# Three fewer half additions a batch on GpSimd in a decoder block with a selective scan

## Chip, cores and metric

One NeuronCore of one Trainium2 chip runs the whole program. The metric is device time in microseconds of one execution; the time before is the median of three runs.

## What is computed

The reference is one decoder layer on x of 8 batches x 112 rows x 512 columns: a normalised selective state-space block, then cross-attention on a context of 375 rows, then a feed-forward block with quantised weights, each added to its input. The change lies in the first block. Cut to what matters here:

```python
def step(h, inp):                       # 112 steps in time, d = 1024 channels, n = 16 states
    dt_t, B_t, C_t, x_t = inp
    dA = jnp.exp(dt_t[..., None] * A)
    h = dA * h + (dt_t * x_t)[..., None] * B_t[:, None, :]
    y = jnp.einsum('bdn,bn->bd', h, C_t)
    return (h, y)
...
y = y + conv_out * d_param
y = y * jax.nn.silu(gate)
return y @ W_out + b_out
```

The sum over the 16 states n in the einsum is what the change redistributes: products of states and C are added in pairs on GpSimd, or not, and TensorE sums what is left.

## The kernel before

The scan stage takes the 8 batches one after the other, on all engines at once. A batch is cut into 16 **units** (UNITS, numbered k = 0 to 15): a unit is 2 tiles of 128 channels by 4 states by 112 steps, 128 partitions x 896 elements. Four units in a row (UPC) make a group, which covers the 16 states of 2 channel tiles. One unit goes through the engines so:

- ScalarE, `decays` (L1131): 8 exponentials give dA of the unit. A ring of 4 buffers (RA) holds it.
- VectorE, `inputs`: at the first unit of a group `step_inputs` (L1395) multiplies dt by conv, both in SBUF, into `dtx`, which lies in PSUM with u. Then L1408 multiplies dtx by B into u.
- VectorE, `scan` (L1417): one scan instruction gives the states h of the unit, in a ring of 8 buffers (RH).
- GpSimd, `outputs` (L1013): multiplies h by C in place. If k is in `halved` (HALVED), a second instruction (L1017) adds the upper two of the four states to the lower two.
- TensorE, `sum_states` (L1256): adds the states into a PSUM bank by matmuls with the identity, one matmul for each state left: two for a halved unit, four for another. Each matmul has two records in the trace.
- VectorE, `gated` (L1436): after each group multiplies the sum by the gate.

Each engine runs a loop over 16 slots a batch. The tuple LAGS says how many slots behind the batch's start an engine takes a unit up: decays 2, inputs 3, scan 4, GpSimd's product 4, TensorE's sum 6, gating 9. The table SLOTS places what prepares the next batch between the units: projections and taps on TensorE (L1200, L1217, L1230, L1242), their evictions and functions on ScalarE (`keep_hidden` L1055, `keep_mixed` L1064, `silus` L1071 and L1077, `keep_xp` L1084 and L1086, `keep_z` L1095, `exp_of` L1101 to L1107, `ln_of` L1112), and on VectorE the three steps of softplus: `softplus_sum` L1372 in slot 14 (z and e, both in SBUF), `softplus_lost` L1379 in slot 15, `softplus` L1386 in slot 1. `softplus_sum` waits for `exp_done`, which ScalarE's L1103 gives. TensorE's output projection of the batch before (L1267) stands in slots 13 and 14 and waits for the first half of `keep_z`; VectorE's `residual` (L1444) in slot 15 waits for it.

Every engine keeps its program order; semaphores join them. On GpSimd `after_shared` puts some products behind VectorE work: the product of a unit k with (k + 2) divisible by 4 waits for the next group's dtx (L1006), those of units 9, 10 and 12 for the three softplus steps (L1001 to L1003). The additions have no such wait. So in program order the addition of unit 1 stands ahead of the wait for dtx of group 1, that of unit 5 ahead of dtx of group 2, and that of unit 8 ahead of the wait for `softplus_sum`. Before the change units 9, 10, 12 and 14 are not halved. In the last batch VectorE takes the products of units 13 and 15 itself (TAKEN).

Of the kernel before, what the change touches and what calls it, by code (L numbers as in the profile page):

```python
# [32 lines left out]

    kh=2, raw=5, silu=8, kx=10, el=12, ln=15,

    halved=(0, 1, 2, 3, 4, 5, 6, 7, 8, 11, 13, 15),

    wq=(0, 1, 2, 3))

# [1483 lines left out]
```

How the kernel before makes its waits and increments, by code:

```python
    def due(eng, s, value):  # L64
        if not isinstance(value, int) or value > 0:
            eng.wait_ge(s, value)
# [20 lines left out]
    def ffn_moments(dve, first, n):  # L88
        for b in range(first, first + n):
            dve.wait_ge(stats2_done, b + 1)
            dve.sem_inc(st2_seen, 1)
            nc.vector.bn_aggr(fmv[:, b, :], stats2[:, b, :]).then_inc(fmv_done, 1)
# [1 line left out]
    def ffn_rstd(act, first, n, calls):  # L95
        act.wait_ge(fmv_done, first + n)
        nc.scalar.activation(flnv[:, first:first + n], fmv[:, first:first + n, 1:2].rearrange("p b o -> p (b o)"), ACT.Ln,
                             bias=feps[0:L, :]).then_inc(fln_done, 1)
        act.wait_ge(fln_done, calls)
        nc.scalar.activation(frstd[:, first:first + n], flnv[:, first:first + n], ACT.Exp, scale=-0.5).then_inc(frs_ready, 1)
# [124 lines left out]
        def factors(dve, i, b, src, dq):  # L226
            mx, q = amax[:, i:i + 1], qs[:, i:i + 1]
            nc.vector.tensor_reduce(mx, src, AX_X, ALU.max, apply_absolute_value=True).then_inc(amax_done[i], 1)
            dve.wait_ge(amax_done[i], b + 1)
            nc.vector.tensor_scalar(mx, mx, Q_EPS, 1.0 / QMAX, ALU.max, ALU.mult).then_inc(step_done[i], 1)
            dve.wait_ge(step_done[i], b + 1)
            nc.vector.reciprocal(q, mx).then_inc(qs_ready[i], 1)
            nc.vector.tensor_tensor(dq, mx, wscale[0:L, i:i + 1], ALU.mult).then_inc(dq_ready[i], 1)
# [19 lines left out]
        def act_up(act, b, p):  # L254
            act.wait_ge(x_step, 2 * b + 2)
            due(act, xqT_psum, b)
```

## Time and profile before

| what | before |
|---|---|
| median of 3 runs | 839.84 us (838.78 to 841.5) |
| profiled execution, its own time | 841.2 us |
| its span, first to last instruction | 839.4 us |
| mean granted TensorE clock | 0.937 |
| busy: TensorE, VectorE, ScalarE, GpSimd | 86%, 74%, 72%, 45% of the span |
| scan stage, in the trace | from about 55 us to 527 us, 56.5 us a batch in batches 1 to 6 |
| L1417, scans | 128, 2008 ns each |
| L1017, half additions on GpSimd | 94, 1133 ns each |

Shares over the whole span mix three blocks with different limits; what the change is worth is read in the scan stage, engine by engine. A row of a timeline gives the start in us, the duration in us, the engine, the line and operation, what it writes and reads with the shape, and in square brackets the idle time of that engine before it with what ended it. PE is TensorE, DVE VectorE, ACT ScalarE, POOL GpSimd.

### The profile page before, as it was taken

How to read it: one execution, taken by the hardware profiler on the slowest of the kernel's cores; microseconds unless marked ns; L12 is line 12 of the kernel's file. 1: busy time of each engine (PE TensorE's matmuls, PEld its weight loads, DVE VectorE, ACT ScalarE, POOL GpSimd, SP SyncE). 2: the span in 40 equal slices, each digit the busy share in tenths (PEclk: the TensorE clock that was granted, in tenths of full speed). 3: DMA queues.
4: the chain of work that ended last, by engine and by line, in shares of the span. 5: the costliest groups of instructions: out<-in, count | busy, mean ns of one | idle time of the engine just before them, and what ended most of it. 6: DMA issues, size and time to landing. Idle time of an engine off the chain costs nothing. (4 is left out here: it accounts for less than half of the span.)

```text
span 839.4 us, 13736 instructions
## 1 busy us (share of the span) xinstructions
PE 719.4 (86%) x4716; PEld 599.2 (71%) x4716; DVE 623.8 (74%) x683; ACT 602.4 (72%) x1611; POOL 378.7 (45%) x234
## 2 busy tenths in 40 slices
PE   5959599898997998989986678796999999986996
PEld 5949489597795996976964446684898888764553
DVE  4248799999999999999999997313344454366983
ACT  2388999999999999999999772455333332158782
POOL 0406769789789798797896983000000000000000
PEclk9969989999999999999998568998999999998998
DMA  8540200201102002002025200791110000000101
GB/s 289 173 165 2 89 1 2 100 13 44 68 0 88 22 0 89 22 12 99 0 89 182 89 1 22 230 316 73 48 49 30 19 36 38 1 1 0 34 23 33
DMA packets 18500, 54.31 MB, mean 65 GB/s; under 512 B 2449, under 2 KB 3473, under 8 KB 16914
## 3 DMA queue, kind: packets, MB, share of 16 engines
q1 hardware_dynamic: 18450, 53.72, 19.1%
q8 instruction: 23, 0.38, 0.2%
q14 instruction: 27, 0.22, 0.1%
HBM read 48.32 MB, written 5.39 MB: 64 GB/s over the span
## 5 line engine op out<-in xcount | busy, mean ns | idle before, releaser
L1013 POOL TENSOR_TENSOR h<-h,bc 128x896 f32<-128x896 f32 x126 | 263.5, 2091 | 105.1 <-DVE h L1417 64.9
L1131 ACT ACTIVATE dA<-dt,a_neg 128x111 f32<-128x111 f32 x1024 | 293.6, 377 | 11.6 <-DVE h L1417 11.1
L1417 DVE TENSOR_TENSOR_SCAN h<-dA,u 128x896 f32<-128x896 f32 x128 | 257.0, 2008 | 7.0 <-ACT dA L1131 7.0
L1256 PE MATMUL yb<-h,ident 128*128 128x224 f32 x640 | 156.4, 389 | 37.9 <-POOL h L1017 17.2
L1256 PEld LDWEIGHTS yb<-h,ident 128*128 128x128 f32 x640 | 125.9, 208 | 61.1 <-POOL h L1017 20.7
L1408 DVE TENSOR_TENSOR u<-u,bc 128x896 f32<-128x896 f32 x128 | 140.4, 1098 | 8.3 <-PE pre L1193 3.4
L1200 PE MATMUL pre<-hT,w_in 128*128 (+1 forms) x1024 | 121.0, 279 | 1.5 <-ACT z L1064 1.1
L1200 PEld LDWEIGHTS pre<-hT,w_in 128*128 128x128 f32 x1024 | 120.8, 196 | 1.8 <-ACT z L1064 1.3
L1017 POOL TENSOR_TENSOR h<-h 128x448 f32<-128x448 f32 x94 | 106.5, 1133 | 7.4
L1267 PE MATMUL pre<-w_out,ym 128*112 128x512 f32 x128 | 64.0, 646 | 5.2 <-ACT z L1095 5.2
L1217 PE MATMUL pre<-hid,diag 128*128 128x112 f32 x512 | 59.7, 275 | 2.5 <-ACT hid L1055 2.5
L1217 PEld LDWEIGHTS pre<-hid,diag 128*128 128x128 f32 x512 | 58.9, 192 | 3.9 <-ACT hid L1055 3.9
L1267 PEld LDWEIGHTS pre<-w_out,ym 128*112 128x112 f32 x128 | 24.2, 194 | 35.8 <-issue 29.9
L1230 PE MATMUL pre<-conv,w_x 128*128 128x112 f32 (+1 forms) x256 | 29.2, 269 | 6.6 <-ACT gate L1077 6.6
L675 PE MATMUL ob<-zT,wvT 128*128 128x112 f32 x256 | 34.7, 280 | 0.0
L1230 PEld LDWEIGHTS pre<-conv,w_x 128*128 128x128 f32 (+1 forms) x256 | 26.7, 151 | 9.7 <-issue 8.9
L739 PE MATMUL probb<-w2T,hqT 128*112 128x512 bf16 x128 | 31.0, 398 | 2.5 <-ACT hqT L434 2.5
L675 PEld LDWEIGHTS ob<-zT,wvT 128*128 128x128 f32 x256 | 32.0, 196 | 0.0
L611 PE MATMUL kb<-hxT,hT 128*128 128x112 f32 x256 | 30.5, 278 | 0.7 <-DVE hxT L490 0.7
L283 PE MATMUL kb<-w1T,xqT 128*112 128x512 bf16 x128 | 30.5, 393 | 0.2 <-ACT xqT L261 0.2
L703 PE MATMUL probb<-woT,oT 128*112 128x512 f32 x64 | 29.7, 607 | 0.5 <-DVE oT L513 0.5
L611 PE MATMUL kb<-qT,w_in 128*128 128x112 f32 x256 | 30.1, 276 | 0.0
(169 smaller groups left out, 965.5 us busy)
## 6 DMA issues: line engine op xcount, KB each, us to landing
bc<-bc_dram SPq DMA_DIRECT2D x8, 1792.0 KB, 6.5
raw<-in_L_ffn_w_dram SPq DMA_DIRECT2D x2, 4096.0 KB, 28.6
w_in<-in_L_attn_W_in_dram SPq DMA_DIRECT2D x8, 512.0 KB, 7.9
hT<-in_ctx_dram SPq DMA_DIRECT2D x4, 750.0 KB
kv<-in_ctx_dram SPq DMA_DIRECT2D x4, 750.0 KB
w_out<-in_L_attn_W_out_dram SPq DMA_DIRECT2D x1, 2048.0 KB, 15.7
x_dram<-x SPq DMA_DIRECT2D x8, 224.0 KB, 2.3
xa<-x_dram SPq DMA_DIRECT2D x8, 224.0 KB, 7.8
```

The source lines that it names most:

```text
L611: i = nc.tensor.matmul(dst[:, m * L:(m + 1) * L], w[:, k, m * P:(m + 1) * P], src[:, k, :], start=(k == 0), stop=(k == KD - 1))
L675: i = nc.tensor.matmul(ob[:, m * L:(m + 1) * L], wvT[:, k, m * P:(m + 1) * P], zT[:, k, :], start=False, stop=(k == KD - 1))
L1013: i = nc.gpsimd.tensor_tensor(states, states, of_states(bc[p], 1, k), ALU.mult)
L1017: i = nc.gpsimd.tensor_tensor(states[:, :, 0:NU // 2, :], states[:, :, 0:NU // 2, :], states[:, :, NU // 2:NU, :], ALU.add)
L1131: i = nc.scalar.activation(dA[:, k % RA, (c * NU + n) * L + 1:(c * NU + n + 1) * L], dt[p][:, ct, 1:L], ACT.Exp, scale=a_neg[:, ct, state: ...
L1200: i = nc.tensor.matmul(dst[:, c * L:(c + 1) * L], w_in[:, k, (first + c) * P:(first + c + 1) * P], turned(b, k), start=(k == 0), stop=(k = ...
L1217: i = nc.tensor.matmul((pre1, pre0)[half][:, c * L:(c + 1) * L], diag[:, k, 4 * half + c, :], hid[:, 4 * half + c, k:k + L], start=(k == 0 ...
L1230: i = nc.tensor.matmul(pre1[0:m, lo:lo + L], w_x[:, c, first:first + m], conv[p][:, c, :], start=(c == 0), stop=(c == CT - 1))
L1256: i = nc.tensor.matmul(yb[g % 2][:, 0:NC * L].rearrange("p (c t) -> p c t", c=NC), ident[:, :], h[:, k % RH, :, n, :], start=False, skip_g ...
L1267: i = nc.tensor.matmul(pre0[0:L, :], y[p][:, c, :], w_out[:, c, :], start=(c == 0), stop=(c == CT - 1))
L1408: nc.vector.tensor_tensor(u[:, k % RU, 0:NC * NU * L].rearrange("p (c n t) -> p c n t", c=NC, n=NU), dtx.unsqueeze(2).broadcast_to([P, NC, ...
L1417: nc.vector.tensor_tensor_scan(states, dA[:, k % RA, :], u[:, k % RU, 0:NC * NU * L], 0.0, ALU.mult, ALU.add).then_inc(scan_done, 1)
```

## The change

Units 1, 5 and 8 leave the tuple `halved`. GpSimd then does only the product for them, and TensorE sums four states of each, where it summed two. The counts on which the engines wait follow from the tuple. Nothing else is touched.

```diff
-    halved=(0, 1, 2, 3, 4, 5, 6, 7, 8, 11, 13, 15),
+    halved=(0, 2, 3, 4, 6, 7, 11, 13, 15),
```

## Rows read from the trace of the kernel before

**Rows 1.** Page: VectorE's busy tenths in 40 slices of the span.
```profile
DVE  4248799999999999999999997313344454366983
```

**Rows 2.** Windows of batches 1 and 3: us, PE, PEld, DVE, ACT, POOL busy, PEclk.
```profile
121.30:177.80 56.50, 51.36 (x342) 44.52 (x341) 55.84 (x46) 56.12 (x177) 46.80 (x29) 1.00 0.12 42
...
234.30:290.80 56.50, 51.67 (x337) 44.51 (x337) 55.84 (x46) 55.15 (x175) 46.80 (x29) 0.97 0.12 41
```

**Rows 3.** Timeline of VectorE in batch 3.
```profile
247.58 0.88 DVE L1395 TENSOR_TENSOR u<-dt,conv 128x224 f32<-128x224 f32 x1
...
260.87 0.97 DVE L1395 TENSOR_TENSOR u<-dt,conv 128x224 f32<-128x224 f32 x1
...
271.22 1.47 DVE L1372 SCALAR_TENSOR_TENSOR z<-z,hid 128x896 f32<-128x896 f32 x1
...
276.52 0.39 DVE L1395 TENSOR_TENSOR u<-dt,conv 128x224 f32<-128x224 f32 x1
```

**Rows 4.** Timeline of GpSimd in batch 3.
```profile
247.06 1.13 POOL L1017 TENSOR_TENSOR h<-h 128x448 f32<-128x448 f32 x1
248.53 2.09 POOL L1013 TENSOR_TENSOR h<-h,bc 128x896 f32<-128x896 f32 x1 [0.34 <-DVE u L1395]
...
270.60 1.14 POOL L1017 TENSOR_TENSOR h<-h 128x448 f32<-128x448 f32 x1
```

**Rows 5.** Line L1395: ns min/median/max, first and last start.
```profile
L1395 DVE TENSOR_TENSOR u<-dt,conv x32: 373/672/1359, 55.0 to 499.9; 128x224 f32<-128x224 f32 x32
```

**Rows 6.** Timelines of ScalarE and VectorE about softplus in batches 0, 1, 2 and 6.
```profile
102.68 1.09 DVE L1372 SCALAR_TENSOR_TENSOR z<-z,hid 128x896 f32<-128x896 f32 x1 [2.94 <-ACT hid L1103]
...
157.02 0.96 ACT L1103 ACTIVATE hid<-hid 128x896 f32<-128x896 f32 x1
...
158.21 1.48 DVE L1372 SCALAR_TENSOR_TENSOR z<-z,hid 128x896 f32<-128x896 f32 x1
...
212.58 0.95 ACT L1103 ACTIVATE hid<-hid 128x896 f32<-128x896 f32 x1
...
438.57 0.95 ACT L1103 ACTIVATE hid<-hid 128x896 f32<-128x896 f32 x1
...
440.69 1.49 DVE L1372 SCALAR_TENSOR_TENSOR z<-z,hid 128x896 f32<-128x896 f32 x1
```

**Rows 7.** ScalarE's waits, 121.3 to 210 us and 210 to 440 us.
```profile
ACT z L1064 <- PE pre L1217: 0.3, 2, 0.2
...
ACT gate L1077 <- DVE ym L1436: 2.7, 4, 0.7
ACT dA L1131 <- DVE h L1417: 1.4, 6, 0.3
```

**Rows 8.** Timeline of TensorE in batches 0 and 2.
```profile
122.26 3.83 PE L1217 MATMUL pre<-hid,diag 128*128 128x112 f32 x32 [0.28 <-ACT hid L1055]
...
195.74 1.69 PE L1256 MATMUL yb<-h,ident 128*128 128x224 f32 x8
197.69 3.66 PE L1230 MATMUL pre<-conv,w_x 128*128 128x112 f32 x32 [0.25 <-ACT gate L1077]
...
207.07 0.94 PE L1256 MATMUL yb<-h,ident 128*128 128x224 f32 x4
...
230.65 1.78 PE L1256 MATMUL yb<-h,ident 128*128 128x224 f32 x8 [0.41 <-POOL h L1013]
```

**Rows 9.** The same timeline: first output half in batches 2 and 3; taps of batch 2.
```profile
210.67 3.69 PE L1267 MATMUL pre<-w_out,ym 128*112 128x512 f32 x8 [0.85 <-ACT z L1095]
...
233.13 1.37 PE L1217 MATMUL pre<-hid,diag 128*128 128x112 f32 x10 [0.70 <-ACT hid L1055]
...
267.25 5.38 PE L1267 MATMUL pre<-w_out,ym 128*112 128x512 f32 x8 [0.95 <-ACT z L1095]
```

**Rows 10.** Timeline of VectorE in batch 7.
```profile
473.36 0.85 DVE L1395 TENSOR_TENSOR u<-dt,conv 128x224 f32<-128x224 f32 x1
...
486.64 0.84 DVE L1395 TENSOR_TENSOR u<-dt,conv 128x224 f32<-128x224 f32 x1
...
502.17 0.69 DVE L1444 TENSOR_TENSOR x<-pre,x 112x512 f32<-112x512 f32 x1 [0.77 <-PE pre L1267]
```

## Prediction

> **What bounds the kernel now.** I read the busy shares in slices first, to find the stage; then the windows of single batches, for the engine with the least idle time; then the timelines of VectorE and GpSimd side by side; and last the waits and timelines of ScalarE and TensorE, to see who is next once VectorE gets faster. VectorE is at nine tenths from about 105 to 500 us [rows 1], and in one batch of 56.50 us it is busy 55.84 [rows 2]: the small rest lies between instructions. It is the bound of batches 1 to 6. But ScalarE is busy 55.15 to 56.12 us of the same 56.50, and TensorE 51.4 to 51.7. That is the point to see here: three engines are within a few per cent of each other, so VectorE's gain is capped soon.
>
> Part of VectorE's time is waiting that the trace books as work. The product dtx (L1395) takes 0.39 us at 276.52 and 0.88 and 0.97 at 247.58 and 260.87 [rows 3], with the same shape; over 32 of them the spread is 373 to 1359 ns [rows 5]. GpSimd's addition that starts at 247.06 ends at 248.19 [rows 4], and dtx ends at 248.46, 0.27 later. So an operation with both inputs in SBUF that meets an addition finishes a fixed time after it. `softplus_sum` at 271.22 does the same: the addition ends at 271.74 and it takes 1.47, against 1.09 in batch 0 where it met none [rows 4, 6].
>
> The Trainium skill ("SBUF — State Buffer", Who interferes with whom) says that a VectorE instruction with two SBUF inputs and a GpSimd instruction that reads SBUF share an exclusive port, and the later one blocks fully. Taken literally, the whole 0.39 us would follow the addition and the first dtx would take 0.61 + 0.39 = 1.00 us. The trace has 0.88, so part of the operation's fixed time runs beside the addition; by the page's rule the relief would be 0.61 there instead of 0.49, and I use the rows.
>
> **The change, part by part.**
>
> *VectorE.* Per batch the additions of units 1, 5 and 8 no longer meet dtx of group 1, dtx of group 2 and `softplus_sum`: 0.88 - 0.39 = 0.49, 0.97 - 0.39 = 0.58, and about 1.48 - 1.08 = 0.40, together 1.47 us a batch. The products of these units still run there, but the one before dtx ends 0.5 us ahead of it, and the product behind waits for it: its wait of 0.34 is ended by dtx [rows 4]. VectorE alone would then need 56.50 - 1.47 = 55.03 us a batch.
>
> *GpSimd.* Loses 24 additions of 1.13 us. It idles already, so nothing is gained by itself.
>
> *TensorE.* Three units a batch have two more matmuls, four more records: eight records take 1.69 us and four 0.94 [rows 8], so 0.75 us for each unit, 2.25 a batch, 18 in all. For units 1 and 5 in steady state there is cover: behind unit 1 TensorE waits 0.25 us for ScalarE's gate [rows 8], and before the output projection, behind unit 5, it waits 0.85 for `keep_z` [rows 9]; what is not covered at the first place falls into later waits of the same stretch. Unit 8 is followed by a long run up to the taps (L1217). In batch 2 two waits stand in that run, 0.41 for GpSimd and 0.70 for ScalarE's eviction [rows 8, 9]: 1.11 against 0.75, so it is covered with 0.36 to spare. In batch 0 the cover is 0.28 [rows 8], so the taps come 0.75 - 0.28 = 0.47 us later. Their eviction on ScalarE already waits about 0.15 us for TensorE in batches 1 and 2 [rows 7], so ScalarE is 0.47 us later from there on. I take the waits of batch 2 as typical because there TensorE's clock was undisturbed.
>
> *ScalarE, who is late next.* `softplus_sum` needs L1103. In batch 0 VectorE waits 2.94 us for it [rows 6], so what the change saves ahead of that is lost. In batch 1 L1103 ends at 157.98 and VectorE starts at 158.21, a slack of 0.23 [rows 6]; VectorE now comes 0.49 + 0.58 = 1.07 earlier and waits. From here ScalarE sets the pace. What is its own period? It ran free twice: from the end at 102.65, where VectorE started at once, to 157.98 it took 55.33 us, and from 157.02 to 212.58 55.56 [rows 6]. I take their mean, 55.45. From 212.58 to 438.57 the four periods are 56.50 each [rows 6], because there ScalarE waited for VectorE: 2.7 us for the gating and 1.4 for scans in that stretch [rows 7]; these go when VectorE is no longer late. Busy time of 55.15 [rows 2] bounds the period below, 55.56 above.
>
> *The sum.* L1103 of batch 1 ends at 157.98 + 0.47 = 158.45. Five periods of 55.45 give 435.70 for that of batch 6; `softplus_sum` follows at 435.74 instead of 440.69: 4.95 gained. Its own shortening adds 0.40. In batch 7 there is no preparation for a next batch and VectorE leads again. Its dtx of group 1 goes from 0.85 to 0.39, 0.46 gained; that of group 2 would give 0.45, but behind it `residual` waits 0.77 us for TensorE's projection [rows 10], so I count nothing for it. Sum 4.95 + 0.40 + 0.46 = 5.8 us. The stages behind depend on the end of this one and are unchanged. The profiled execution took 841.2 us with a span of 839.4, 1.4 above the median of 839.84: it would come to 835.4, and the median to 839.84 - 5.8 = 834.0.
>
> Bounds: with ScalarE at 55.15 the five periods give 1.5 us more, with 55.56 they give 0.55 less; the 0.45 and up to 0.77 more in batch 7 if TensorE is quicker there. That is 831.3 to 834.6, against 834.0 for the value taken.
>
> **The rivals.**
>
> *A. VectorE stays the bound throughout.* Then 6 x 1.47 + 0.46 + 0.45 = 9.7 us go, and the time is 830.1. For it: ScalarE's waits for scans [rows 7] show that its exponentials run as far ahead of them as the ring allows. Against it: the slack of 0.23 us in batch 1 [rows 6], and a ScalarE that is busy longer than 55.03.
>
> *B. TensorE's clock drops stay on the path.* In batch 3 the first output half takes 5.38 us, in batch 2 3.69 [rows 9], because the granted clock fell to 1.2 GHz from 2.4 after a stretch of short waits; the batch's mean clock is 0.97 against 1.00 [rows 2]. Before the change this is hidden by ScalarE's waits for VectorE. With the waits gone, a drop of 1.69 less 0.36 to spare costs 1.33 us of ScalarE's period. Two such batches cost 2.7: 836.7. Four would cost 5.3: 839.3. Against it: TensorE now has 2.25 us more work in a period that is 1 us shorter, and the added sums fill just these waits. The Trainium skill ("TensorE: Matmul & The Clock Gate", A second HAM failure mode) says that small idle gaps between groups of matmuls are enough to make the clock swing; if that rules here, this rival holds.
>
> *C. Slower: TensorE becomes the bound by such drops.* Place: the run from `keep_z` to the taps, in every batch. If both output halves run at 1.2 GHz, TensorE loses 2 x 1.69 - 0.36 = 3.0 us a batch, five times 15.1, less the 5.8: 849.1. It decides against the change from a loss of 5.8 / 5 = 1.2 us a batch upwards. For it: 18 us of matmuls are new on an engine busy over 90% of a batch. Against it: the drops come after idle stretches, and there are fewer.
>
> *D. The operations stay long.* If VectorE's wait came from the products as well, dtx would only meet another instruction: 839.8. Against it: dtx ends with the addition each time, 0.27 us behind it, and the product that follows is ordered behind dtx by a wait [rows 3, 4].
>
> **How the numbers follow.** Forecast 0.63, A 0.08, B 0.14 (half of it within 0.3%), C 0.07, D 0.08. A measurement of this kernel can tell about 0.3%, 2.5 us, from no change. Faster: 0.63 + 0.08 + 0.07 = 0.78; the same: 0.07 + 0.08 = 0.15; slower: C, 0.07. The range takes in A at 830.1 at its lower end, the forecast with its bounds, and B with two to three drops at its upper, 838.0.
>
> **What would show it.** After the change dtx should take 0.39 us in groups 1 and 2 and stay as it is in group 0, where the addition of unit 13 remains; `softplus_sum` about 1.08. VectorE should show a new wait before `softplus_sum` for L1103, 0.3 to 0.9 us a batch, and the period should be 55.3 to 55.6 us. ScalarE's waits for the gating and the scans should be gone. TensorE's busy time should be up by about 2.2 us a batch at a clock of 1.00. If the period is near 55.0 with no such wait, A was right; if ScalarE waits over 1 us before L1064 for TensorE, B or C; if dtx is still long, D.

## The result, and the profile after

The changed kernel took 830.37 us (median of 4 runs, 829.66 to 831.03) against 840.67 for the kernel before (median of 4, 838.78 to 841.86): ratio 0.9879, interval 0.9857 to 0.9902, some 10.3 us faster. The forecast was 834.0 in a range of 830.0 to 838.0. The profiled execution took 830.27 us with a span of 828.4. The kernel before scatters between two groups: of 14 executions run beside e10 below, six took 833.1 to 836.1 us at a mean granted clock of 0.948 to 0.953 and eight 839.4 to 845.0 at 0.935 to 0.939, and the traced one, 841.2 at 0.937, is of the upper group. The sign and the order of the steps came as forecast; the size did not, and the sections below work out how much of the difference belongs to the change.

VectorE's timeline in batch 3, to be read beside [rows 3]:

```profile
245.49 0.38 DVE L1395 TENSOR_TENSOR u<-dt,conv 128x224 f32<-128x224 f32 x1
...
258.29 0.38 DVE L1395 TENSOR_TENSOR u<-dt,conv 128x224 f32<-128x224 f32 x1
...
268.37 1.09 DVE L1372 SCALAR_TENSOR_TENSOR z<-z,hid 128x896 f32<-128x896 f32 x1 [0.25 <-ACT hid L1103]
...
273.29 0.40 DVE L1395 TENSOR_TENSOR u<-dt,conv 128x224 f32<-128x224 f32 x1
```

The two long products of dt and conv are at 0.38 us, `softplus_sum` at 1.09, and in front of it stands a wait that was not there before, for ScalarE's exponential. GpSimd in the same stretch:

```profile
255.72 2.09 POOL L1013 TENSOR_TENSOR h<-h,bc 128x896 f32<-128x896 f32 x1
258.74 2.09 POOL L1013 TENSOR_TENSOR h<-h,bc 128x896 f32<-128x896 f32 x1 [0.93 <-DVE u L1395]
```

The product of unit 5 ends at 257.81, 0.48 ahead of dtx, and the next one waits for dtx, so nothing is met. Windows of batches 3 and 7, columns as in [rows 2]:

```profile
232.20:287.56 55.36, 52.13 (x348) 46.48 (x348) 54.45 (x45) 54.97 (x174) 43.44 (x26) 1.00 0.11 42
...
453.66:517.80 64.14, 45.96 (x159) 31.50 (x158) 58.26 (x50) 39.03 (x132) 42.91 (x25) 0.86 0.13 47
```

The period is 55.36 us where it was 56.50. ScalarE (fourth busy time) has 54.97 of it, VectorE 54.45: the engine with no time left has changed. The mean clock is 1.00 where it was 0.97 in batch 3. The waits of VectorE and ScalarE from 120 to 450 us (us in sum, times, the longest) tell the same:

```profile
DVE z L1372 <- ACT hid L1103: 2.2, 6, 0.9
...
ACT z L1064 <- PE pre L1217: 1.1, 6, 0.2
```

ScalarE's 4.1 us of waits for VectorE [rows 7] are gone, only the 0.18 us a batch for TensorE's taps is left. At the end of the stage, VectorE in batch 7, beside [rows 10]:

```profile
466.75 0.37 DVE L1395 TENSOR_TENSOR u<-dt,conv 128x224 f32<-128x224 f32 x1
...
479.54 0.38 DVE L1395 TENSOR_TENSOR u<-dt,conv 128x224 f32<-128x224 f32 x1
...
493.76 0.68 DVE L1444 TENSOR_TENSOR x<-pre,x 112x512 f32<-112x512 f32 x1
```

`residual` has no wait any more. A table of the stage for the kernels that keep `softplus_sum` in slot 14 (e8 and e11, which move it, stand further below), worked out from start and end times in the timelines: from `softplus_sum` (L1372) of batch 0 to that of batch 6; from there to the residual inside batch 7; from that to the end of the last residual; and the rest of the span behind it (us).

| kernel | L1372, batch 0 to 6 | to residual in batch 7 | to the last residual | behind |
|---|---|---|---|---|
| before | 338.02 | 61.48 | 25.37 | 311.87 |
| the change | 332.19 | 59.30 | 24.09 | 310.58 |
| the change again (e10) | 332.08 | 59.30 | 24.05 | 310.54 |
| units 1, 5 (e1) | 331.98 | 59.59 | 25.53 | 312.04 |
| unit 8 (e2) | 336.06 | 60.22 | 24.32 | 311.89 |
| 1, 5, 8, 13 (e3) | 336.79 | 59.01 | 25.47 | 309.86 |
| 7, 11, 15 (e4) | 337.58 | 62.03 | 24.33 | 312.13 |
| batch 7 alone (e5) | 338.05 | 59.65 | 24.13 | 310.69 |
| all but batch 7 (e6) | 332.09 | 60.63 | 22.73 | 310.67 |
| other order (e7) | 335.56 | 61.40 | 24.32 | 311.72 |
| less ScalarE work (e9) | 329.57 | 59.27 | 25.35 | 312.18 |

Of the 11.0 us between the two spans, 5.83 lie in the first column and 2.18 in the second. The first follows what is done to a kernel: e5, the old kernel in batches 0 to 6, repeats the one before within 0.03 us, and e6 and e10, the changed one there, repeat the change within 0.11. The second is made up of `softplus_sum`, the two dtx and the wait of the residual. The 1.28 and 1.29 of the last two columns can't be put down to the change: those columns move by up to 2.8 us between kernels, in both directions. The last 0.40 lie ahead of the first column.

### The profile page after: what moved, and what is told of

It reads as the page before. It is cut to its first block and busy times, and to the rows that moved or that the text cites. A ratio compares the mean times of both kernels' runs of the same rounds, so it can differ in the third digit from the quotient of the medians.

```text
span 828.4 us, 13886 instructions
## 1 busy us (share of the span) xinstructions
PE 718.3 (87%) x4812; PEld 608.4 (73%) x4812; DVE 613.2 (74%) x683; ACT 601.6 (73%) x1611; POOL 351.9 (42%) x210
## 5 line engine op out<-in xcount | busy, mean ns | idle before, releaser
L1256 PE MATMUL yb<-h,ident 128*128 128x224 f32 x736 | 165.7, 372 | 30.6 <-POOL h L1017 14.4
L1256 PEld LDWEIGHTS yb<-h,ident 128*128 128x128 f32 x736 | 140.9, 200 | 48.5 <-issue 15.9
L1017 POOL TENSOR_TENSOR h<-h 128x448 f32<-128x448 f32 x70 | 79.4, 1135 | 5.5
L1267 PE MATMUL pre<-w_out,ym 128*112 128x512 f32 x128 | 58.3, 597 | 8.1 <-ACT z L1095 7.2
L1267 PEld LDWEIGHTS pre<-w_out,ym 128*112 128x112 f32 x128 | 22.0, 177 | 34.8 <-issue 28.4
L611 PEld LDWEIGHTS kb<-hxT,hT 128*128 128x128 f32 x256 | 29.2, 192 | 1.2 <-DVE hxT L490 0.9
```

Source lines behind the costliest of these rows:

```text
L611: i = nc.tensor.matmul(dst[:, m * L:(m + 1) * L], w[:, k, m * P:(m + 1) * P], src[:, k, :], start=(k == 0), stop=(k == KD - 1))
L1017: i = nc.gpsimd.tensor_tensor(states[:, :, 0:NU // 2, :], states[:, :, 0:NU // 2, :], states[:, :, NU // 2:NU, :], ALU.add)
L1256: i = nc.tensor.matmul(yb[g % 2][:, 0:NC * L].rearrange("p (c t) -> p c t", c=NC), ident[:, :], h[:, k % RH, :, n, :], start=False, skip_g ...
L1267: i = nc.tensor.matmul(pre0[0:L, :], y[p][:, c, :], w_out[:, c, :], start=(c == 0), stop=(c == CT - 1))
```

## The experiments

Labels are those of the table. The times are medians, each with a ratio to runs of the kernel before that were made beside it.

**e1, e2: the parts of the change.** From the tuple after:

```diff
-    halved=(0, 2, 3, 4, 6, 7, 11, 13, 15),
+    halved=(0, 2, 3, 4, 6, 7, 8, 11, 13, 15),
```

> Only units 1 and 5 lose their half addition; unit 8 keeps it. Theory S (ScalarE caps the gain at a period of 55.36 us a batch): VectorE alone now needs 56.50 - 1.07 = 55.43, almost the same as the cap, so the period is 55.4 to 55.5, softplus_sum still takes 1.47, and the time is 0.5 to 1.5 us above that of the whole change. Rival V (VectorE's shortened operations simply add up): 6 x 0.40 = 2.4 us above the whole change.

```diff
-    halved=(0, 2, 3, 4, 6, 7, 11, 13, 15),
+    halved=(0, 1, 2, 3, 4, 5, 6, 7, 11, 13, 15),
```

> Only unit 8 loses its half addition; units 1 and 5 keep theirs. Theories S and V agree on batches 1 to 6: VectorE stays the bound at 56.1 us a batch, 2.4 us gained in the six batches. With the whole change at 10.3 and the part for units 1 and 5 near 9, the parts would add up to more than the whole under S, and to the whole under V.

e1 took 832.4 us, ratio 0.9899 (0.9865 to 0.9932); e2 835.27, ratio 0.9939 (0.9917 to 0.9960). In the first column of the table units 1 and 5 alone win 6.04, unit 8 alone 1.96, both together 5.83: less than 6.04 + 1.96, and no more than units 1 and 5 alone. The parts do not add, as a cap would have it and simple addition would not. e1's own trace of `softplus_sum` in batch 5 shows why:

```profile
377.86 1.31 DVE L1372 SCALAR_TENSOR_TENSOR z<-z,hid 128x896 f32<-128x896 f32 x1
```

and the view of its line gives what ended the idle time ahead of it, in us and times:

```profile
  ACT hid L1103: 4.4, 5
```

Here too VectorE waits for L1103, five times with the one of batch 0, and while it waits the addition of unit 8 partly runs out, so `softplus_sum` takes 1.31 and not the 1.47 that was expected; the period was 55.33. In the time e1 lies 2.0 us above the whole change (1.4 above its repeat, e10), more than the 0.5 to 1.5 expected, but in the traces that is 1.4 in the last sums and 1.5 behind the stage.

**e3: one unit more.**

```diff
-    halved=(0, 2, 3, 4, 6, 7, 11, 13, 15),
+    halved=(0, 2, 3, 4, 6, 7, 11, 15),
```

> Units 1, 5, 8 and also 13 lose their half addition: dtx of group 0 no longer meets one (0.67 to 0.39 us). Rival V: VectorE needs 0.28 us less a batch, about 1.7 us faster than the whole change. Theory S: the period does not follow VectorE; and the sum of unit 13 stands between the two halves of the taps on TensorE, on whose end ScalarE's L1064 already waits 0.17 us, so its 0.75 us more go straight into ScalarE's period: 56.1 us a batch, about 3.7 us slower than the whole change.

836.21 us, ratio 0.9959 (0.9942 to 0.9976): some 5 us slower than the whole change, although dtx of group 0 is short now and VectorE has less to do. Its waits of ScalarE and VectorE, 120 to 450 us, and the window of batch 3:

```profile
ACT z L1064 <- PE pre L1217: 5.7, 6, 1.1
...
DVE z L1372 <- ACT hid L1103: 8.6, 6, 2.1
```

```profile
232.00:288.10 56.10, 52.81 (x353) 47.16 (x352) 54.12 (x45) 54.96 (x174) 42.27 (x25) 1.00 0.11 41
```

The period is 56.10 us, as worked out ahead. TensorE has 3.3 us free in it, and its 0.75 us for unit 13 still cost 0.75: they stand between the halves of the taps, on whose end ScalarE waits. ScalarE's work is the same 54.96; it is late by 0.93 a batch at L1064, and VectorE passes that on as 1.3 before `softplus_sum`.

**e4: as many units, but others.**

```diff
-    halved=(0, 2, 3, 4, 6, 7, 11, 13, 15),
+    halved=(0, 1, 2, 3, 4, 5, 6, 8, 13),
```

> Three other units, 7, 11 and 15, lose their half addition; 1, 5 and 8 keep theirs, so GpSimd and TensorE do as much as with the whole change in batches 0 to 6, but the three meetings with VectorE stay. Theory S: period 56.3 to 56.5 us in batches 1 to 6, gain there under 1 us; with what the clock gives in batch 7, 0 to 3 us in all. Rival N (fewer GpSimd instructions or a busier TensorE make the gain, whatever they meet): as the whole change, about 10 us.

838.39 us, ratio 0.9970 (0.9950 to 0.9991). The products of dt and conv stay as they were (median 676 ns over 32, against 672 before [rows 5] and 375 with the change), the period is 56.39, and the first column wins 0.44. Fewer additions and a busier TensorE are worth next to nothing where they meet no VectorE operation.

**e7: the same additions in another order.** On GpSimd, from the kernel before:

```diff
                             pool.wait_ge(prod_done, len(HALVED) * b + sum(not taken(b, i) for i in HALVED if i < k) + 1)
+                            if k in (1, 5):
+                                pool.wait_ge(dtx_ready, GROUPS * b + k // UPC + 2)
+                            if k == 8 and not (isinstance(b, int) and b == B - 1):
+                                pool.wait_ge(sum_done, b + 2)
```

> All 12 half additions stay, but those of units 1, 5 and 8 wait for dtx of groups 1 and 2 and for softplus_sum; TensorE's work is that of before. GpSimd's additions start about 0.9 us later, so the product of unit 5 now ends about 0.7 us after dtx of group 2 starts, and that of unit 8 about 0.5 after softplus_sum starts. If products block VectorE as additions do: dtx of group 1 0.38 us, of group 2 0.9 to 1.0, softplus_sum 1.3 to 1.5, period about 56.0, some 3 us faster than before. If only the additions do: all three short, period 55.3 to 55.5, about as fast as the whole change.

837.16 us, ratio 0.9967 (0.9951 to 0.9983). VectorE and GpSimd about dtx of group 2 in batch 3 (line numbers are higher by four here):

```profile
259.44 0.87 DVE L1399 TENSOR_TENSOR u<-dt,conv 128x224 f32<-128x224 f32 x1
```

```profile
257.97 2.08 POOL L1013 TENSOR_TENSOR h<-h,bc 128x896 f32<-128x896 f32 x1
260.39 1.14 POOL L1021 TENSOR_TENSOR h<-h 128x448 f32<-128x448 f32 x1 [0.34 <-DVE u L1399]
```

The addition waits now, but the product of unit 5 ends at 260.05, and dtx at 260.31: 0.26 behind a product, as it was 0.27 behind an addition. So it is not the addition as such: a GpSimd product holds up VectorE's operation on two SBUF inputs as well. dtx of group 1 was 0.37 to 0.38, `softplus_sum` 1.37, the period 56.06. And `softplus_lost` (L1383 here), 1.06 us before and with the change, meets the product behind the addition that waits and takes 1.36:

```profile
273.90 1.36 DVE L1383 SCALAR_TENSOR_TENSOR z<-dt,z 128x896 f32<-128x896 f32 x1
```

The three gains, 0.50, 0.10 and 0.10, less this 0.30 make the 0.4 us by which the period is shorter. Waiting moves the meeting; leaving the addition out ends it.

**e9: is it ScalarE's own work?**

```diff
-                        for c in range(NC):
+                        for c in range(1):
                             ct = NC * g + c
                             i = nc.scalar.activation(yb[g % 2][:, c * L:(c + 1) * L], conv[p][:, ct, :], ACT.Identity,
```

> The whole change, with one of ScalarE's two skip-term activations of each group left out: the term conv times d_param is missing for every second channel tile, and ScalarE has 4 x 0.31 = 1.2 us less to do a batch. Theory S (ScalarE's own work sets 55.36): the period falls to VectorE's 55.0 to 55.1 and the wait of 0.27 before softplus_sum goes. Rival R (a ring of TensorE and ScalarE through keep_z and the taps sets it, as with unit 13): the period stays at 55.3 and L1064 waits about 1 us for TensorE.

This kernel leaves out half of the skip terms, so it shows only where the time goes. One run took 828.73 us. The window of about batch 3, and what ended VectorE's idle time before `softplus_sum` in the whole run:

```profile
230.00:285.00 55.00, 52.19 (x351) 46.47 (x350) 54.31 (x44) 54.24 (x171) 43.47 (x26) 1.00 0.11 42
```

```profile
  ACT hid L1103: 2.7, 1
```

The period is 54.97, about the 55.03 worked out for VectorE alone, and the only listed wait before `softplus_sum` is that of batch 0; L1064 waits for TensorE twice in six batches, 0.7 us in all, and ScalarE's waits for scans (1.4 us) and gating (0.7) are back. With 0.7 us less of ScalarE's work a batch VectorE is the bound again: it was ScalarE's work that capped the change, not the ring through TensorE.

**e5, e6: batch 7 apart.** The tuple of the last batch is made a second entry, and `halved(b)` picks it where b is the constant 7 (e5, from the tuple after, with cuts):

```diff
-    halved=(0, 2, 3, 4, 6, 7, 11, 13, 15),
+    halved=(0, 1, 2, 3, 4, 5, 6, 7, 8, 11, 13, 15), halved_last=(0, 2, 3, 4, 6, 7, 11, 13, 15),
...
+            def halved(b):
+                return at["halved_last"] if isinstance(b, int) and b == B - 1 else HALVED
...
-                        if k in HALVED:
+                        if k in halved(b):
```

e5 has the changed tuple there and the old one before, e6 the other way about.

> Units 1, 5 and 8 lose their half addition in batch 7 alone; batches 0 to 6 as before. From softplus_sum of batch 6 to the end of the stage the kernel before took 86.9 us and the whole change 83.4. Theory K (the rest of the gain is made in batch 7: 0.94 from its two dtx, 0.77 from the wait for the projection, and more because TensorE has more matmuls there and its clock is granted at 2.4 GHz longer): about 83.8 here, 2.5 to 3.5 us faster than before. Rival Z (the clock of that stretch is a matter of where it falls, not of the change): 0.9 to 1.7 us.

> The change in batches 0 to 6, batch 7 as before. Theory S with K: period 55.36 us, from softplus_sum of batch 0 to that of batch 6 5.8 us less than before, and then 86.4 us to the end of the stage (86.9 less 0.40 for softplus_sum): 6.2 us faster than before in all. Rival Z: as the whole change but for the two dtx of batch 7, about 9 us.

e5: 836.67 us, ratio 0.9964 (0.9948 to 0.9981); from `softplus_sum` of batch 6 to the end of the stage 83.8, as expected of theory K. e6: 829.78 us, ratio 0.9888 (0.9861 to 0.9915); that stretch 83.4 where K expected 86.4. So K fails as a whole. Z does no better: it expected 0.9 to 1.7 us of e5, which won 3.6, though its 9 us for e6 are nearer to the 10.5 measured than K's 6.2. The second column keeps to K: in batch 7 the changed tuple takes 0.48 from each of the two dtx, and the wait of the residual for TensorE is 0 in e5 and 0.29 in e6. But in the third column e6, with the old tuple, is the shortest of all, 22.73. There the sums after the last scan, which VectorE waits for, ran at 2.4 GHz, and VectorE waited 0.82 us for them; it was 2.18 with the change and 3.03 before. TensorE's last sums and last projection, before and with the change, and its last sums in e6:

```profile
518.10 4.84 PE L1256 MATMUL yb<-h,ident 128*128 128x224 f32 x12 [3.69 <-POOL h L1013]
522.75 4.07 PE L1267 MATMUL pre<-w_out,ym 128*112 128x512 f32 x8
```

```profile
509.69 4.00 PE L1256 MATMUL yb<-h,ident 128*128 128x224 f32 x12 [3.73 <-POOL h L1013]
513.52 3.60 PE L1267 MATMUL pre<-w_out,ym 128*112 128x512 f32 x8
```

```profile
510.56 2.63 PE L1260 MATMUL yb<-h,ident 128*128 128x224 f32 x12 [3.69 <-POOL h L1017]
```

In all three TensorE idles for 3.7 us first; the mean granted clock of the sums was 0.50 before, 0.63 with the change and 1.00 in e6. So the change gets 1.3 us in this column which e3 (25.47) does not get, whose batch 7 leaves out the same additions (the product of unit 13 is VectorE's there), nor e1 (25.53), which keeps only that of unit 8.

**e10, e11: the change again, and `softplus_sum` a slot later.** e8 and e11 are the same kernel:

```diff
-    z=12, parts=14, lost=15, res=15, last_res=11, sp=1,
+    z=12, parts=15, lost=15, res=15, last_res=11, sp=1,
```

> The whole change, and softplus_sum moved from slot 14 to slot 15 on VectorE, behind one more product and scan. The waits of VectorE for L1103, 2.96 us in batch 0, 0.88 in batch 1 and 0.27 in the others, should go. Theory S: ScalarE's period stays 55.36, so only the head start is won, at most what the exponentials are ahead of the scans: 1 to 2.7 us faster than the whole change. If the place of softplus_sum was the cap and not ScalarE's own work, the period falls to 55.0 and 4 to 5 us are won.

> The whole change once more, unaltered, in a call of its own. In the traces the change accounts for about 8.0 us up to the last projection; 3.0 more of the 11.0 between the two profiled executions lie in the start, in the last sums and behind the stage, where other kernels of this study differ as much without the cause. If those are chance the gain here is 7 to 9 us, if they belong to the change 10 to 11.

> The kernel with softplus_sum in slot 15 once more, beside the whole change on the same chip. From softplus_sum of batch 0 to dtx of the last batch its trace was 1.5 us shorter than that of the whole change. If that holds in the time: 0.5 to 2.5 us faster than the whole change; if chance in the last sums covers it, no difference.

e8: 831.35 us, ratio 0.9891 (0.9867 to 0.9916). All waits for L1103 are gone; the period stays at 55.33. From `softplus_sum` of batch 0 to the residual in batch 7 it takes 390.0 us, the change 391.5: 1.5 won, inside the 1 to 2.7 that a head start allows. Side by side, e10 took 831.01 us, ratio 0.9909 (0.9876 to 0.9941), and e11 830.91, ratio 0.9910 (0.9869 to 0.9950): no difference in the time, because e11's last two columns are 0.3 and 1.6 us longer (24.31 and 312.18). No complete version tried beats the change by more than can be measured; e6, without the change in batch 7, is as fast.

## Why the prediction came out as it did

**VectorE's meetings:** right. 0.88, 0.97 and 1.47 went to 0.38, 0.38 and 1.09; e4 and e7 show that the meeting makes the cost. Rival D is excluded as a description of the change, though its thought, that products block too, is true: e7 shows it, and the order of the kernel keeps them apart.

**ScalarE as the next bound:** right. Its wait shows in the profile after, the sub-additivity in e1 and e2, the cause in e9. Rival A predicted 830.1, nearer to the measured time than the forecast, and is wrong: the period was 55.36 and not 55.03, and a wait for ScalarE stood before `softplus_sum` in every batch: 0.88 us in batch 1 and 0.25 to 0.27 in the others, a little under the 0.3 that the forecast gave as least. A near number is no proof of its mechanism.

**ScalarE's period:** taken as 55.45, measured 55.36, which over five periods is 0.45 us. The busy time of 55.15 was no lower bound: it fell to 54.97 too. **The delay in batch 0:** counted as 0.47, measured about 0.05: the first exponential interval went from 55.33 to 55.38. The taps came 0.12 us later, measured from `softplus_sum`, and ScalarE's wait for them grew from 0.17 to 0.21 us. These two make the 5.83 of the first column instead of 4.95.

**Batch 7:** here the forecast was too small. Counted were 0.40 and 0.46; measured are 2.18: 0.40 for `softplus_sum`, 0.48 and 0.46 for the two dtx, 0.77 for the wait of the residual, which went, and a rest of 0.07. The step "behind it `residual` waits 0.77 us for TensorE's projection [rows 10], so I count nothing for it" took that wait as fixed. The projection's first half in batch 7, before and with the change:

```profile
492.33 5.62 PE L1267 MATMUL pre<-w_out,ym 128*112 128x512 f32 x8
```

```profile
483.97 3.60 PE L1267 MATMUL pre<-w_out,ym 128*112 128x512 f32 x8
```

The mean granted clock was 0.64 in the first and 1.00 in the second, behind the added sums. The first half took 3.60 in e5 as well, where nothing but these three additions of batch 7 was left out. But they do not settle it alone: with all of them in place the half took 5.14 us in e6 and 4.42 in e7, and with them left out 4.50 in e8. What sets the clock there is not shown, so whether the 0.77 comes with the change every time is not shown either. The bounds had this upside as "the 0.45 and up to 0.77 more"; the sum did not.

**The number:** 830.37 lies below the forecast's own bounds, 831.3 to 834.6, and inside the range only because that reached down to rival A's 830.1. The 8.0 us of the next paragraph would have given 831.8, within the bounds. That the range held is in part luck.

**What belongs to the change:** 8.0 us by the first two columns. The repeat's 8.6 (839.58 to 831.01) agrees with it, though its interval runs from 5.0 to 10.4 us; the 10.3 of the first comparison holds 2 to 3 us of the last two columns and the start.

**Rivals B and C:** the clock drops did not stay on the path. The mean granted clock was 1.00, that is 2.4 GHz, in each window of batches 1 to 5, and ScalarE was left with 0.18 us a batch of waiting for TensorE; in batch 6 it was 0.95, and the period 55.36 there too. The Trainium skill ("TensorE: Matmul & The Clock Gate", A second HAM failure mode) tells of a kernel whose small idle gaps between groups of matmuls made the clock swing; here gaps were left, 1.39 and 1.23 us in batch 3, and no swing came in that batch. TensorE's extra work was 1.7 us a batch (50.46 in a stretch of 336 records before, 52.13 with 348 after), less than the 2.25 that were added up from rows; a part of that is that sums which ran as two groups of four before (0.94 and 1.02 us in batch 3, at unit 5) now run as one group of twelve (2.45). But e3 shows that C's mechanism, TensorE ahead of ScalarE, exists, at another place and with no clock drop at all.

**The port:** the Trainium skill ("SBUF — State Buffer", Who interferes with whom) has the later of two such instructions block until the first is done. e7 agrees for a product as the rows did for an addition; the measured gain of dtx in group 1, 0.50 us, is that of the rows and not the 0.61 of the rule taken literally.

Open is what sets the clock in the projection of batch 7 and in the sums after the last scan, and the 2 us by which the work behind the stage differs between kernels (309.86 to 312.18) where none of it was touched. Two traces of the whole change agree in both last columns within 0.05 us; no run here separates their cause.

## What to carry to other kernels

Look for one shape of instruction with two durations: the excess can be a wait that counts as busy time, and the timelines of the other engines say for whom. When two engines are within a few per cent of each other, work out the second engine's own period before adding up the first one's savings, and ask on which semaphore it will show. And put added work not where an engine has idle time in sum, but ahead of a wait that can take it up: 0.75 us cost next to nothing for units 1, 5 and 8 and all of it for unit 13.

## What had not been expected

From the residual in batch 7 to the last one took 25.37 us before and 22.73 in e6, with the same tuple in that batch, by whether TensorE's clock was granted at 1.2 or 2.4 GHz after its idle time of 3.7 us. And removing half of ScalarE's skip terms shortened the period by 0.4 us only: VectorE was the bound again at once.
